# Key and query dot products moved from VectorE to group matmuls on TensorE, with small DMAs that bring the wanted entries to their tokens

### What is the reference?

```python
q, k = sum_norm(elu(q) + 1), sum_norm(elu(k) + 1)     # sum_norm: divide by the sum over the head's 32
def ff_step(W, inp):                                   # over the 8 positions, for each token and head
    qt, kt, vt, bt = inp
    v_old = einsum('bhij,bhj->bhi', W, kt)
    W = W + (bt * (vt - v_old))[..., :, None] * kt[..., None, :]
    return W, einsum('bhij,bhj->bhi', W, qt)
_, z = scan(ff_step, W0, (q, k, v, beta))
_, hs = scan(rec_step, (R0, h0), (z, softmax(rk), rv, rbeta))   # a second, recurrent one over z
h = h + x + hs @ out_W.T
h = h + moe(layer_norm(h))                             # 16 experts, the best two of each token
```

### What does the change do?

Keys and queries are projected with the head's entries on partitions and tokens along the free axis, and elu is applied in that layout, woven into the recurrence of the tile before. For each group of 16 tokens, TensorE multiplies all keys (and a row of ones, for the sums) with all keys and queries: 8 matmuls that give 128 x 256 each, of which only entries of a token with itself are wanted. ScalarE copies the four banks into one of two buffers, which share their memory with the gate rows and the expert activations. SyncE then sends 16 DMAs a group, one for each token, of 8 runs of 512 bytes, to the token's partition: 128 DMAs a tile. On VectorE `dot` is left with one scaling over 7 x 8 x 16 values and one over 8. The order of VectorE's work also changes: `dot` comes right after `mix`, `delta` is woven with `back`, and `gates` with the small preparation stages.

```diff
-BESIDE = [[], [("v", 0)], [("kq", 0), ("v", 1)], [("kq", 1), ("kq", 2), ("rv", 0)],
-          [("kq", 3), ("kq", 4), ("v", 2), ("v", 3)], [("kq", 5), ("kq", 6), ("v", 4), ("rv", 1)],
-          [("kq", 7), ("v", 5), ("v", 6), ("rv", 2)], [("v", 7), ("rv", 3)]]
+BESIDE = [[("kq", 0)],
+          [("kq", 1), ("v", 0)],
+          [("kq", 2), ("v", 1)],
+          [("kq", 3), ("v", 2)],
+          [("gram", 0), ("gram", 1), ("v", 3), ("rv", 0)],
+          [("gram", 2), ("gram", 3), ("gram", 4), ("v", 4), ("rv", 1)],
+          [("gram", 5), ("gram", 6), ("gram", 7), ("v", 5), ("rv", 2)],
+          [("v", 6), ("v", 7), ("rv", 3)]]
...
+GROUP = 16
+GRAMS = P // GROUP
+ELU_AT = {15: 1, 24: 1, 33: 1, 36: 2}
...
+        gram = [gb_all[:].rearrange("p i e n -> p (i e n)").rearrange("p (n h s) -> p n h s", n=GROUP, h=H),
+                hT_all[:].rearrange("p i a n -> p (i a n)").rearrange("p (n h s) -> p n h s", n=GROUP, h=H)]
...
+            def move_grams(t):                                        # SyncE
+                wait(sp, v_did["dots"], t * STEPS["dots"])
+                for gg in range(GRAMS):
+                    sp.wait_ge(gram_copied, 2 * (t * GRAMS + gg) + 2)
+                    sp.wait_ge(ring_taken, fill(t - 1, "gram", 2 * gg + 1) + 1)
+                    for n in range(GROUP):
+                        tok = gg * GROUP + n
+                        sp.dma_start(raw[tok:tok + 1].rearrange("p i h s -> p i (h s)"),
+                                     gram[gg % 2][n::GROUP, n].rearrange("p h s -> p (h s)")
+                                     ).then_inc(gram_moved[gg % 2], 16)
...
+                if t > 0:
+                    gate_rows(t - 1)
+                if t < NT - 1:
+                    move_grams(t + 1)
+                if t > 0:
+                    store(t - 1)
...
             def mix(t):                                               # VectorE
-                dve.wait_ge(ring_taken, fill(t - 1, "kq", ROWS - 1) + 1)
-                a.did(V.scalar_tensor_tensor(out=kq[:], in0=ex[:], scalar=1.0, in1=kq[:], op0=ALU.min, op1=ALU.add))
...
+                for half in range(2):
+                    dve.wait_ge(gram_moved[half], t * (GRAM_DMA * GRAMS // 2) + GRAM_DMA * GRAMS // 2)
+                a.did(V.reciprocal(ik[:], raw[:, 0, :, 0:ROWS]))
...
-                a.did(V.tensor_reduce(ksum[:], kq[:], AX, ALU.add))
...
             def dot(t):
-                for i in range(ROWS):
-                    m = 2 * ROWS - 1 - 2 * i
-                    buf = prod if i % 2 == 0 else ex
-                    a.did(V.tensor_tensor(buf[:, :, 0:m, :], kq[:, :, 2 * i + 1:, :],
-                                          kq[:, :, 2 * i:2 * i + 1, :].broadcast_to([P, H, m, DH]), ALU.mult))
...
-                    a.did(V.tensor_reduce(dots[:, :, i, 2 * i + 1:], buf[:, :, 0:m, :], AX, ALU.add))
...
+                a.did(V.tensor_tensor(dots[:, :, 0:m, :].rearrange("p h i s -> p i h s"), raw[:, 1:],
+                                      mk[:].unsqueeze(1).broadcast_to([P, m, H, SLOTS]), ALU.mult))
...
             def iteration(t):
...
+                mixing = chain(mix(t), dot(t))
+                starting = init(t)
+                small = chain(islice(starting, 1), rk_sum(t), starting, r_dot(t), r_delta(t))
...
+                    run(mixing)
                     before = back(t - 1)
-                    run(islice(mixing, MIX_BEFORE_BACK))
-                    weave(mixing, before, BACK_PER_MIX)
+                    weave(delta(t), before, 1)
                     run(before)
                     run(rk_prep(t))
-                    gating = gates(t - 1)
-                    weave(islice(dotting, 2), gating, GATES_PER_DOT)
-                    run(gating)
-                weave(dotting, small, SMALL_PER_DOT)
-                weave(delta(t), small, 1)
+                    weave(gates(t - 1), small, 1)
                 run(small)
...
+                keys = iter(() if last else elu(t + 1))
                 for k, _ in enumerate(halves[0]):
                     next(halves[1], None)
+                    for _ in range(ELU_AT.get(k, 0)):
+                        next(keys, None)
...
+            def gram_of(t, gg):                                       # TensorE
...
+                wait(pe, gram_copied, 2 * (t * GRAMS + gg))
...
+                for c in range(2):
+                    for hl in range(HL):
+                        rows = slice(hl * DH, (hl + 1) * DH)
+                        mm = T_.matmul(banks[hl][:, c * SLOTS * GROUP:(c + 1) * SLOTS * GROUP], kqT[rows, c, gg, 0:ROWS, :].rearrange("k s n -> k (s n)"),
+                                       kqT[rows, c, gg, 1:, :].rearrange("k s n -> k (s n)"), start=True, stop=True)
...
+            def gram_taken(t, gg):                                    # ScalarE
+                if gg >= 2:
+
+                    act.wait_ge(gram_moved[gg % 2], t * (GRAM_DMA * GRAMS // 2) + GRAM_DMA * (gg // 2))
...
+                    S.copy(*turned(l1_ps[hl], hl)).then_inc(gram_copied, 1)
+                for a in range(2):
+                    take(t - 1, "gram", 2 * gg + a, lambda ps: [lambda: S.copy(*turned(ps[:], 2 + a))])
```

More of the change, by code:

```diff
@@ L58, with fills_of @@
 BACK2 = [("xfT", 0), ("xfT", 1), ("gT", 0)]
-BESIDE = [[],
[7 rows of a table removed]
+BESIDE = [[("kq", 0)],
[6 more added lines that the diff above has]
+          [("v", 6), ("v", 7), ("rv", 3)]]
+def fills_of(what, i):
+    return [(what, 2 * i), (what, 2 * i + 1)] if what in ("kq", "gram") else [(what, i)]
+AHEAD = [one for step in BESIDE for what, i in step for one in fills_of(what, i)]
 SLOTS_BESIDE = [1, 1, 1, 1, 0, 0, 0, 0]
@@ L80, in ring_order @@
 def ring_order(back, own, ahead):
-    return BACK1 * back + OWN * own + BACK2 * back + [("oT", 0)] * ahead + sum(BESIDE, []) * ahead
+    return BACK1 * back + OWN * own + BACK2 * back + [("oT", 0)] * ahead + AHEAD * ahead
 FULL = ring_order(True, True, True)
@@ L87 @@
         NT: ring_order(True, False, False)}
-STEPS = dict(setup=20 + RSQRT + ROWS + 8, encode=9 + RSQRT, front=NORM + 6 + RSQRT, mix=8, dots=17, rkprep=2, rksum=4, rdots=15,
+STEPS = dict(setup=20 + RSQRT + ROWS + 8, encode=9 + RSQRT, front=NORM + 6 + RSQRT, mix=6, dots=2, elu=5, rkprep=2, rksum=4, rdots=15,
              back=NORM + 2, gates=19, init=2, delta=14, rdelta=13, rec0=74, rec1=74, tail=NORM + 5)
@@ L135, in close @@
         assert self.n == STEPS[self.name], (self.name, self.n)
[L139 to L142, removed]
+GROUP = 16
+GRAMS = P // GROUP
+HL = H // 2
+SLOTS = 2 * ROWS
+GRAM_DMA = 16 * GROUP
+ELU_AT = {15: 1, 24: 1, 33: 1, 36: 2}
 Y_ROW = 4
@@ L204, in build @@
         gamb = sb("gamb", [P, 2, D])
-        kq = sb("kq", [P, H, 2 * ROWS, DH])
-        ex = sb("ex", [P, H, 2 * ROWS, DH])
-        prod = sb("prod", [P, H, 2 * ROWS, DH])
+        kqT = sb("kqT", [P, 2, GRAMS, 1 + SLOTS, GROUP])
+        exT = sb("exT", [P, 2, GRAMS, ROWS, GROUP])
+        last_kq = sb("last_kq", [P, 2, P])
+        head_sum = sb("head_sum", [P, HL])
+        raw = sb("raw", [P, ROWS, H, SLOTS])
+        raw_last = sb("raw_last", [P, H])
+        prod = sb("prod", [P, H, ROWS + 1, DH])
+        wbuf = sb("wbuf", [P, H, ROWS * ROWS])
         u = sb("u", [P, H, ROWS, DH])
@@ L226, in build @@
         br = sb("br", [P, ROWS, 2, H])
-        ksum = sb("ksum", [P, H, 2 * ROWS])
-        ik = sb("ik", [P, H, 2 * ROWS])
-        mk = sb("mk", [P, H, 2 * ROWS])
+        ik = sb("ik", [P, H, ROWS])
+        mk = sb("mk", [P, H, SLOTS])
         rkm = sb("rkm", [P, H, ROWS])
@@ L251, in build @@
         gT = sb("gT", [P, P])
-        gb = [sb(f"gb{i}", [P, CHUNK, 512]) for i in range(GB_SLOTS)]
+        gb_all = sb("gb_all", [P, GB_SLOTS, CHUNK, 512])
+        gb = [gb_all[:, i] for i in range(GB_SLOTS)]
         gx = [sb(f"gx{i}", [P, 512]) for i in range(2)]
-        hT = [sb(f"hT{i}", [F, GROUPS, 512]) for i in range(2)]
+        hT_all = sb("hT_all", [F, 2, GROUPS, 512])
+        hT = [hT_all[:, i] for i in range(2)]
+        gram = [gb_all[:].rearrange("p i e n -> p (i e n)").rearrange("p (n h s) -> p n h s", n=GROUP, h=H),
+                hT_all[:].rearrange("p i a n -> p (i a n)").rearrange("p (n h s) -> p n h s", n=GROUP, h=H)]
         hb = sb("hb", [P, ROWS, D])
@@ L331, in build @@
         hs_copied = [sem(f"hs_copied{i}") for i in range(2)]
+        ones_set = sem("ones_set")
+        gram_full = sem("gram_full")
+        gram_copied = sem("gram_copied")
+        gram_moved = [sem(f"gram_moved{i}") for i in range(2)]
         out_stored = sem("out_stored")
@@ L395, in _, with grams_moved @@
                 sp.dma_start(b2rows[at:at + (E - 1) * ROWS + 1:ROWS, r, :], fb2).then_inc(b2_loaded, 16)
+            def move_grams(t):
[8 more added lines that the diff above has]
+                                     ).then_inc(gram_moved[gg % 2], 16)
+            def grams_moved(tiles):
+                for half in range(2):
```

(192 more changed lines are left out.)

18 lines of the change are left out of this document (9 added, 9 removed), and 7 rows, old and new, of the table BESIDE.

### What does the profiler show before the change?

One profiled execution on the slowest core, in us unless ns is written; L12 is line 12 of the kernel. 1 busy time (PEld: TensorE's weight loads), 2 busy tenths in 40 slices (PEclk: granted clock), 3 DMA queues, 4 the chain that ended last, 5 costly groups with the idle time before them and its releaser, 6 DMA issues.

```text
span 3217.3 us, 32910 instructions
## 1 busy us (share of the span) xinstructions
PE 1937.4 (60%) x9586; PEld 1210.0 (38%) x9586; DVE 2833.0 (88%) x5343; ACT 768.4 (24%) x1648; POOL 480.4 (15%) x261
## 2 busy tenths in 40 slices
PE   2771856565674756566484656657485656658475
PEld 1440624335251523325161433525162332516161
DVE  1569899998989899998989999899999999899982
ACT  0340222222222222222222222222222222222212
POOL 0000030110303030030303012030303002030302
PEclk9875777787786877687787778779677768778687
DMA  2000020100202010110202011020201011020202
GB/s 64 0 0 0 1 53 1 35 22 6 52 4 53 0 44 13 24 33 4 53 4 53 0 31 26 4 53 4 53 0 48 9 24 33 3 53 3 53 4 57
DMA packets 66130, 78.59 MB, mean 24 GB/s; under 512 B 28639, under 2 KB 33024, under 8 KB 65794
## 3 DMA queue, kind: packets, MB, share of 16 engines
q1 hardware_dynamic: 66018, 77.51, 9.7%
HBM read 72.25 MB, written 5.24 MB: 24 GB/s over the span
## 4 chain that ended last, share of the span: by engine, by line
DVE 45%; issue 27%; PE 19%; ACT 5%; SPq 2%; DVEq 1%; DMA 0%; POOL 0%; ACTq 0%; POOLq 0%
PE h_ps L1126 10%; DVE dots L656 3%; DVE rdots L713 3%; PE ring_ps L1043 3%; DVE prod L790 3%; DVE qd L794 2%; DVE zprod L770 2%; DVE prod L809 2%; DVE ksum L625 2%; SPq L357 2%; DVE prod L652 2%; DVE hs L709 2%; DVE u L667 1%; ACT ex L1283 1%; DVE rk L680 1%
## 5 line engine op out<-in xcount | busy, mean ns | idle before, releaser
L440 POOL TENSOR_TENSOR gx<-xT,gb 128x512 f32<-128x512 f32 x256 | 479.7, 1886 | 2717.1 <-DMA gb<-g_rows 2273.9
L1126 PE MATMUL h_ps<-zprod,ident 128*128 128x128 f32 x2304 | 393.1, 343 | 343.4 <-DVE zprod L770 319.4
L1126 PEld LDWEIGHTS h_ps<-zprod,ident 128*128 128x128 f32 x2304 | 370.1, 253 | 430.6 <-issue 394.3
L1157 PE MATMUL l_pair<-gx,w 64*128 64x512 f32 x1024 | 344.9, 726 | 203.3 <-POOL gx L440 161.2
L1043 PE MATMUL ring_ps<-slowT,oT 64*128 64x256 f32 (+2 forms) x1024 | 329.8, 539 | 121.2 <-ACT kq L1284 109.0
L1334 ACT ACTIVATE hT<-l_pair 128x1024 f32<-128x1024 f32 x256 | 263.7, 1030 | 484.8 <-PE l_pair L1157 484.8
L1126 PE MATMUL h_ps<-prod,ident 128*128 128x128 f32 x2304 | 305.8, 290 | 104.5 <-DVE prod L809 104.5
L1126 PEld LDWEIGHTS h_ps<-prod,ident 128*128 128x128 f32 x2304 | 284.9, 202 | 120.1 <-DVE prod L809 119.8
L1366 ACT ACTIVATE eh<-eh 128x128 f32<-128x128 f32 x224 | 69.6, 311 | 1063.7 <-DVE eh L821 1063.7
L1170 PE MATMUL y_ps<-hT,w 128*64 128x512 f32 x1024 | 306.7, 680 | 0.1
L1043 PEld LDWEIGHTS ring_ps<-slowT,oT 64*128 64x128 f32 x1024 | 160.2, 217 | 233.9 <-ACT kq L1284 173.3
(11 more groups left out here) (185 smaller groups left out, 2769.8 us busy)
## 6 DMA issues: line engine op xcount, KB each, us to landing
gb<-g_rows SPq DMA_DIRECT2D x256, 256.0 KB, 4.0
out_h<-h_all SPq DMA_DIRECT2D x16, 256.0 KB, 2.9
prod<-in_dft SPq DMA_DIRECT2D x1, 1536.0 KB
w<-in_L_ffn_w SPq DMA_DIRECT2D x3, 512.0 KB
g_rows<-gT SPq DMA_DIRECT2D x16, 64.0 KB, 1.5
ex<-in_phase SPq DMA_DIRECT2D x1, 873.0 KB
u<-in_L_attn_slow_W SPq DMA_DIRECT2D x2, 324.0 KB
b2rows<-in_L_ffn_b SPq DMA_DIRECT2D x8, 4.0 KB, 2.0
```

The costliest lines, as they stand in the source:

```text
L440: pool.tensor_tensor(gx[e % 2][:], xT[:], gb[slot][:, e % CHUNK, :], ALU.mult).then_inc(gx_ready, 1)
L1126: mm = T_.matmul(h_ps[half][:, 0:HH * DH], ident[:], src[:, half * HH:(half + 1) * HH, j, :], start=(j == 0 and not last), stop=(j == m - ...
L1157: mm = T_.matmul(l1_ps[a], w1[rows, e, :], gx[e % 2][rows, :], start=True, stop=True)
```

### How long did it take before?

| what | value |
|---|---|
| time, median of 3 runs | 3202.9 us (3200.78 to 3218.14) |
| profiled execution: its time, its span | 3219.14 us, 3217.3 us |
| busy: PE, DVE, ACT, POOL | 1937.4, 2833.0, 768.4, 480.4 us |
| share of the chain that ended last: DVE, issue, PE, ACT | 45, 27, 19, 5 % |
| granted TensorE clock, mean | 0.768 |
| elu over keys and queries, one | 4.43 us, one a tile |
| sum over keys and queries, one | 4.36 us, one a tile |

### What happened to the run time?

Run time went up by 13.8%.

The changed kernel takes 3653.3 us (median of 4 runs, 3646.3 to 3657.1) against 3208.0 us (median of 4 runs of the kernel before): 1.138 times the time before, 95% interval 1.134 to 1.142. The profiled execution took 3656.38 us, its span is 3654.5 us.

What follows compares the result with a forecast made beforehand. Late gates and the experts behind them, then 128 DMA issues, bound the tile: 7 us gained before the recurrence, then 108 to 112 us instead of 84, about 20 us more for 15 tiles, 300 us; 3480 us stated, range 3210 to 3760.

Steps and rivals of the forecast that it cites:

- the experts need 44.5 us behind the gates: Mid-tile: TensorE works through the experts after the gate transpose, then idles 17.8 us, so the experts need some 44.5 us.
- VectorE's 43 us a tile: VectorE's removed products, reductions and key sum, about 43 us of a 184 us tile; only 17.8 us counts if gates stay.
- the gates near 48 us after the tile's start: Gates come near 48 us instead of 37.5, behind delta steps and sixteen woven preparation steps, though 17 us before them goes.
- The strongest way to the other side: Case for a faster kernel: DMAs issue in 0.2 us or experts follow gates sooner; 25 us a tile kept, near 2830; chance 0.15.
- the "or": Either DMAs issuing in 0.2 us or experts following their gates sooner would suffice for a faster kernel, near 2830 us.
- four terms of the sum: Parts of the tile estimate, from recurrence start to DMA issues and next tile; sum about 20 us more a tile.
- The issue: SyncE's queue: at 0.45 us a small DMA, 128 issues make 58 us a tile.
- The DMAs were to begin 47 us into the recurrence: The 128 DMAs can start only in row 4, about 47 us into the recurrence, whose end waits for them.
- The landing and the two buffers: End of tile: two buffers in turn, each with a landing near 2 us and ScalarE waiting in order, stretch the 58 us.
- 108 to 112: The next tile starts some 108 to 112 us after the recurrence began, instead of 84.
- The gain ahead of the recurrence: Tile start to recurrence: the recurrence begins near 93 us instead of 100, a gain of 7.

### Why was the prediction right?

The forecast was slower, 3480 us with a range of 3210 to 3760; it measured 3653.3 us (before: 3208.0).

**Main cause.** What holds a tile is the new chain of small DMAs, behind experts that still wait for late gates. A tile of the changed kernel is one ring: gates, 13 expert slots, the first rows of the recurrence, then group matmuls, copies and 128 small DMAs, behind which the next tile starts. The last link is new: 128 issues at 0.61 us take 78.2 us and begin only in row 4 of the recurrence's 8. With the DMAs cut to 8 a tile and the groups' matmuls and copies cut down as well (most dot products are then left out), the kernel took 3098.2 us, 33.7 us less for each tile. The change had made a tile longer by 24.3 us (181.3 to 205.6), so these two are more than the whole of the loss; the 9.4 us beyond it are a part of VectorE's saving that then counts. Neither cut alone shows this: with few DMAs but whole groups the time was 3404.6 us, with small groups but all DMAs 3645.3 us, since either chain still held the tile when the other was gone.

**Where the saving went.** The prediction said that the experts need 44.5 us behind the gates, so VectorE's 43 us a tile would count only in part. In the trace of after, TensorE's gate transpose starts 43.8 us before the recurrence, and VectorE, ready 6.6 us after that transpose, waits 32.7 us for the recurrence's sums. VectorE's busy time fell from 2833.0 to 2144.3 us and the difference became waiting: 738.1 us in all for these sums, where it was 41.9 before.

**The gates' place.** The prediction put the gates near 48 us after the tile's start, because sixteen preparation steps are woven between theirs; it was 42.9 us. The delay was real: running the gates unwoven, with nothing else altered, brought 3376.5 us, 17.6 us a tile; with DMAs and groups cut as well, the same move took 3098.2 to 2827.9 us. So this one line costs some 17 us a tile, yet without it the change is still 5% slower than the kernel before.

**The strongest way to the other side** was DMAs that issue in 0.2 us or experts that come sooner, near 2830 us. Neither came: a DMA took 0.61 us, and the recurrence stood 43.8 us behind the gates as forecast. Neither was tried just so. What comes nearest are gates, and with them experts, that come earlier, 3376.5 us by themselves, and 8 DMAs a tile instead of 128, 3404.6 us: each is still slower than the kernel before, so the "or" is not borne out. Only with the DMAs, the groups' work and the gates all altered did the kernel take 2827.9 us.

**What was mis-sized.** The order of the chains was right, but four terms of the sum were off, partly against each other, so part of the forecast's nearness is luck. (The sum itself, 3203 and 300 us, gives 3503 us; the 3480 us stated stands without a reason.)

- The issue was put at 0.45 us, between the 0.33 and 0.59 us of two DMAs in the trace before. One went out every 0.61 us: 78 us for 128 instead of 58.
- The DMAs were to begin 47 us into the recurrence; it was 42.2. The landing and the two buffers were to stretch the chain by another 3 to 7 us; it was 1.2 us, from the end of the last issue to the next tile. From the recurrence's start to the next tile it took 121.2 us, not 108 to 112, some 11 us more for each tile.
- The gain ahead of the recurrence was put at 7 us; it was 13.4 (86.7 instead of 100.1 us), for the gates came earlier than thought.
- The first tile was left out. Its eight groups and 128 DMAs have no recurrence of an earlier tile beside them; its key sums are inverted at 323.3 us instead of 247.5, 76 us that the sum did not hold. With DMAs and groups cut down it is 269.7 us, so 54 of the 76 are theirs. These 76 and 15 tiles of 24.3 us are 440 of the 445 us that the execution grew.

The landing that the prediction feared adds little: the queue issues almost without a gap between the groups. The Trainium skill, "SBUF — State Buffer", section "The DMA setup-cost knee", puts a roughly fixed 2 us on each transfer, mostly completion, with a setup of some 50 ns and a few hundred ns. The run with DMAs of 512 bytes agrees on the first, with 1.7 us to landing; but in this kernel that part is hidden by the transfers that follow, and what adds up is the time between two issues in one queue, 0.61 us a DMA.

### What carries over to other kernels?

Count the DMAs that one queue must issue between the moment its data exist and the moment they are needed, and multiply by the issue time of a like DMA in the trace, at its upper end: 128 at 0.61 us are 78 us, and with an eighth of the bytes they were no shorter. (Sharing the issues among the queues of several engines was not tried.) Before work is taken from the busiest engine, read what that engine would wait for next: here TensorE idled only 17.8 us ahead of the recurrence, so most of 43 us had nowhere to go until the gates moved. Where two new chains run side by side, take both away as well as each, since each alone hides the other.

### What did the runs show of the hardware?

- A DMA from SBUF to SBUF took the queue 559 ns (median) with 8 runs of 512 bytes from 8 partitions, and 589 ns with one such run from one partition; at 16 in a row one went out each 0.61 and 0.63 us. I had thought it possible that one run would take less than half. The first makes 16 packets, the second 32, by the queue's counts of 66018 without them, 98786 and 131554 with 2048 of them.
- GpSimd and VectorE slow each other. GpSimd's gate product took 1886 ns (mean) before and 1296 ns after, when VectorE mostly waits beside it; VectorE's product of 128 x 2048 fell from a median of 3348 to 2281 ns, now that it runs while GpSimd is idle. The Trainium skill, "SBUF — State Buffer", section "Who interferes with whom", says that a VectorE instruction with two SBUF inputs contends with a GpSimd instruction that reads SBUF; this trace agrees.
